# Macaron layer (experts, state-space mixer, experts): two layer-norm operations go from VectorE to GpSimd, and expert outputs are added in pairs on GpSimd before TensorE turns them

**Profile.** One profiled execution on the slowest core, in us unless ns is written; L12 is line 12 of the kernel. 1 busy time (PEld: TensorE's weight loads), 2 busy tenths in 40 slices (PEclk: granted clock), 3 DMA queues, 4 the chain that ended last, 5 costly groups with the idle time before them and its releaser, 6 DMA issues.

```text
span 532.2 us, 6152 instructions
## 1 busy us (share of the span) xinstructions
PE 496.9 (93%) x1825; PEld 304.6 (57%) x1825; DVE 367.5 (69%) x626; ACT 337.6 (63%) x532; POOL 267.6 (50%) x198
## 2 busy tenths in 40 slices
PE   3999998999899999899999687999997999999997
PEld 2666655656565556466456354465664666666664
DVE  2343134498799799999899999898979989331102
ACT  3464449866579986567996466878655666344442
POOL 2200220285783589757739964666978674520000
PEclk9999999899999999999999979899998999999999
DMA  7830010768984858969895676879768997006100
GB/s 235 233 129 1 0 42 11 271 195 250 266 185 94 208 154 268 245 135 207 180 264 212 164 159 136 189 156 302 255 144 203 251 273 150 1 0 187 33 0 22
DMA packets 33086, 85.25 MB, mean 160 GB/s; under 512 B 4134, under 2 KB 12764, under 8 KB 33052
## 3 DMA queue, kind: packets, MB, share of 16 engines
q1 hardware_dynamic: 25564, 57.58, 34.0%
q0 software_dynamic: 7488, 27.27, 26.2%
HBM read 56.13 MB, written 1.44 MB: 108 GB/s over the span
## 4 chain that ended last, share of the span: by engine, by line
PE 56%; DVE 15%; issue 13%; ACT 8%; POOL 4%; DMA 3%; DVEq 0%; POOLq 0%; ACTq 0%
PE ye_ps L536 26%; PE z_ps L525 21%; DVE d_ps L708 8%; PE yt_ps L545 3%; DVE read L721 3%; POOL inject L355 2%; DMA y_odd<-read 2%; ACT d_ps L475 2%; ACT hid L414 2%; DMA u<-read 1%; PE side_ps L504 1%; PE side_ps L573 1%; DVE y_part L673 1%; PE side_ps L583 1%; ACT L443 1%
## 5 line engine op out<-in xcount | busy, mean ns | idle before, releaser
L536 PE MATMUL ye_ps<-hid,w 128*128 128x512 f32 x512 | 265.2, 600 | 3.8 <-DVE y_part L673 3.8
L414 ACT ACTIVATE hid<-z_ps,vec_cols 128x512 f32<-128x512 f32 x256 | 171.3, 683 | 101.0 <-PE z_ps L525 100.1
L355 POOL TENSOR_TENSOR inject<-dtu,b_bc 128x1024 f32<-128x1024 f32 x64 | 160.1, 2596 | 44.3 <-DVE dtu L703 35.1
L525 PE MATMUL z_ps<-f_xhi,w_hi 128*128 128x512 f32 x256 | 175.3, 685 | 4.3 <-ACT hid L414 3.8
L708 DVE TENSOR_TENSOR_SCAN d_ps<-d_ps,inject 128x512 f32<-128x512 f32 x128 | 154.4, 1221 | 12.8 <-ACT d_ps L475 10.3
L475 ACT ACTIVATE d_ps<-xpad,a_neg 128x512 f32<-128x512 f32 x128 | 87.0, 688 | 62.5 <-DVE read L721 57.3
L536 PEld LDWEIGHTS ye_ps<-hid,w 128*128 128x128 f32 x512 | 97.1, 190 | 28.6 <-issue 4.5
L673 DVE SCALAR_TENSOR_TENSOR y_part<-ye_ps,vec_cols,mask_bc 128x512 f32<-128x512 f32 x64 | 47.3, 742 | 90.7 <-PE ye_ps L536 67.7
L525 PE MATMUL z_ps<-f_xlo,w_hi 128*128 128x512 f32 x256 | 102.7, 401 | 0.1
L525 PE MATMUL z_ps<-f_xhi,w_lo 128*128 128x512 f32 x256 | 101.6, 397 | 0.0
L721 DVE TENSOR_TENSOR read<-d_ps,c_bc 128x512 f32<-128x512 f32 x120 | 80.5, 685 | 10.5 <-DMA u<-read 1.9
(11 more groups left out here) (101 smaller groups left out, 337.5 us busy)
## 6 DMA issues: line engine op xcount, KB each, us to landing
mask_bc<-mask_dram SPq DMA_DIRECT2D x32, 512.0 KB, 7.1
b_bc<-bc_dram SPq DMA_DIRECT2D x32, 512.0 KB, 5.6
c_bc<-bc_dram SPq DMA_DIRECT2D x32, 512.0 KB, 6.0
u<-read POOLq DMA_DIRECT2D x28, 512.0 KB, 6.1
y_odd<-read POOLq DMA_DIRECT2D x24, 512.0 KB, 6.6
w<-in_L_ffn_W_dram SPq DMA_DIRECT2D x4, 512.0 KB, 6.8
b_bc<-in_L_ffn_W_dram SPq DMA_DIRECT2D x6, 256.0 KB, 5.8
xres<-in_L_attn_x_dram SPq DMA_DIRECT2D x4, 256.0 KB, 5.3
```

The source lines that it names most:

```text
L355: nc.gpsimd.tensor_tensor(inject[:, n % NINJ, :, :], dtu[:, m % 2, :, :], bcast, ALU.mult).then_inc(m_inject, 1)
L414: nc.scalar.activation(hid[:, n % NHB, :], z_ps[n % 2][:, :], ACT.Relu, bias=vec_cols[:, i:i + 1]).then_inc(f_relu, 1)
L525: mm = nc.tensor.matmul(z_ps[n % 2][:, :], w[:, i // HT, cols], v[:, g % 2, :], start=(k == 0), stop=(k == 2))
L536: nc.tensor.matmul(ye_ps[e % 2][:, :], w2[:, e % E, ht, :], hid[:, v % NHB, :], start=(ht == 0), stop=(ht == HT - 1)).then_inc(f_down, 1)
```

**Old kernel.**

- time, median of 3 runs: 533.67 us (532.51 to 535.59)
- profiled execution, own time: 533.99 us
- its span: 532.2 us
- granted clock of TensorE, mean: 0.984
- TensorE matmul busy: 496.9 us, 93%
- VectorE (DVE) busy: 367.5 us, 69%
- ScalarE (ACT) busy: 337.6 us, 63%
- GpSimd (POOL) busy: 267.6 us, 50%
- chain that ended last, by engine: PE 56%, DVE 15%, issue 13%, ACT 8%, POOL 4%, DMA 3%

**Reference program.**

```python
def ffn(x, W_gate, W1, b1, W2, b2):
    gate = einsum('bsd,de->bse', x, W_gate)
    kth = top_k(gate, 2)[0][..., -1:]
    mask = softmax(where(gate >= kth, gate, -inf), axis=-1)
    h = relu(einsum('bsd,edh->bseh', x, W1) + b1)
    y = einsum('bseh,ehd->bsed', h, W2) + b2
    return (y * mask[..., None]).mean(axis=-2)

def mixer(x, ...):          # state-space mixer, 256 channels, 16 states
    ...
    state = exp(dt * a) * state + dt * b * u     # scan over the 512 positions
    y = sum over states of state * c
    y = (y + D_param * u) * silu(z)
    return y @ out_proj_w

x = x + 0.5 * ffn(layernorm(x), ...)
x = x + mixer(layernorm(x), ...)
x = x + 0.5 * ffn(layernorm(x), ...)
```

**Change tried.** Three things change. VectorE no longer makes variance plus epsilon and the negated mean; GpSimd adds epsilon itself ahead of the power, and subtracts the mean. A new step of GpSimd, pair, adds the scaled outputs of two experts in place in y_part, and the step tr of TensorE turns that sum, four transposes for two experts; the last pair of pass 0 and the last pair of pass 7 are not added by GpSimd, and TensorE turns both of their members. The ring y_part has four buffers in place of two. The order strings of all engines are new; they are cut here. The new pair steps are the letter g in GpSimd's string; there are 32 tr steps where there were 64.

```diff
@@ -58,7 +58,6 @@
 
         f_stat = sb("f_stat", [P, TT, 6])
         f_mv = sb("f_mv", [P, TT, 2])
-        f_var = sb("f_var", [P, TT])
         f_rstd = sb("f_rstd", [P, TT])
         f_xT = sb("f_xT", [P, T])
         f_norm = f_xT[:, :].rearrange("p (t d) -> p t d", d=D)
@@ -76,11 +75,11 @@
         mask_bc = sb("mask_bc", [P, E, T])
         NHB = 4
         hid = sb("hid", [P, NHB, T])
-        y_part = sb("y_part", [P, 2, T])
+        NYP = 4
+        y_part = sb("y_part", [P, NYP, T])
 
         m_stat = sb("m_stat", [P, TT, 6])
         m_mv = sb("m_mv", [P, TT, 2])
-        m_var = sb("m_var", [P, TT])
         m_rstd = sb("m_rstd", [P, TT])
         m_xhi = sb("m_xhi", [P, T], f32r)
         m_xlo = sb("m_xlo", [P, T], f32r)
@@ -136,7 +135,7 @@
         f_mturned, f_mcopied = sem("f_mturned"), sem("f_mcopied")
         mask_out, mask_in = sem("mask_out"), [sem(f"mask_in{c}") for c in range(E // 2)]
         f_up, f_relu, f_down = sem("f_up"), sem("f_relu"), sem("f_down")
-        f_scaled, f_acc, f_epi = sem("f_scaled"), sem("f_acc"), sem("f_epi")
+        f_scaled, f_paired, f_acc, f_epi = sem("f_scaled"), sem("f_paired"), sem("f_acc"), sem("f_epi")
 
         m_ln, m_pow, m_normed = sem("m_ln"), sem("m_pow"), sem("m_normed")
         m_turned, m_hi, m_lo = sem("m_turned"), sem("m_hi"), sem("m_lo")
@@ -161,7 +160,7 @@
 
         STEPS = dict(
             sp=dict(a="mask_out", b="mask_in", c="bc_out", d="b_in", e="c_in", f="store"),
-            pool=dict(a="norm", b="mnorm", c="inject", d="sum", e="gather", f="join"),
+            pool=dict(a="norm", b="mnorm", c="inject", g="pair", d="sum", e="gather", f="join"),
             act=dict(a="w1_high", b="xcopy", c="vec", d="gexp", e="maskT", f="relu", g="mixer_weights", h="m_xhi", i="evac",
                      j="tap0", k="silu_u", l="silu_z", m="proj", n="dtlin", o="exp", p="log", q="skip", r="decay0", s="decay1"),
             pe=dict(a="turn", b="vec", c="gate", d="mask", e="unit", f="tr", g="mturn", h="inproj", i="xproj", j="dtproj",
@@ -171,28 +170,28 @@
 
         ORDER = dict(
...
 
 
         def steps(engine):
@@ -242,6 +241,17 @@
             if s_ % 2 == 0:
                 return m_even, 16 * (EVENS * m + s_ // 2 + 1)
             return m_odd, 16 * (ODDS * m + (s_ - 1) // 2)
+
+        PER = E // 2
+        APART = (PER - 1, PER * PASSES - 1)
+        PAIRED = [k for k in range(PER * PASSES) if k not in APART]
+
+        def freed(n):
+
+            k = n // 2
+            if n % 2 == 0 or k in APART:
+                return f_acc, k + 1
+            return f_paired, PAIRED.index(k) + 1
 
         def head_bank(st, n):
             if side_bank(st, n):
@@ -326,22 +336,29 @@
             nc.gpsimd.memset(xpad[:, :, :, 0:TAPS - 1], 0.0).then_inc(const_set, 1)
             pool.wait_ge(const_set, 2)
 
-            def normalise(src, mv, var, rstd, norm, ln, power, norm_free, normed, n):
-                pool.wait_ge(ln, 3 * n + 3)
-                nc.gpsimd.tensor_tensor(rstd[:, :], var[:, :], neg_half[:, :], ALU.pow).then_inc(power, 1)
-                pool.wait_ge(power, n + 1)
+            def normalise(src, mv, rstd, norm, ln, power, norm_free, normed, n):
+                pool.wait_ge(ln, 2 * n + 2)
+                nc.gpsimd.tensor_scalar(rstd[:, :], mv[:, :, 1], EPS, None, ALU.add).then_inc(power, 1)
+                pool.wait_ge(power, 2 * n + 1)
+                nc.gpsimd.tensor_tensor(rstd[:, :], rstd[:, :], neg_half[:, :], ALU.pow).then_inc(power, 1)
+                pool.wait_ge(power, 2 * n + 2)
                 if n > 0:
                     pool.wait_ge(norm_free, n)
                 for t in range(TT):
                     ins = nc.gpsimd.tensor_scalar(norm[:, t, :], src[:, t, :], mv[:, t, 0:1], rstd[:, t:t + 1],
-                                                  ALU.add, ALU.mult)
+                                                  ALU.subtract, ALU.mult)
                 ins.then_inc(normed, 1)
 
             for st, n in steps("pool"):
+                if st == "pair":
+                    k = PAIRED[n]
+                    first, second = y_part[:, 2 * k % NYP, :], y_part[:, (2 * k + 1) % NYP, :]
+                    pool.wait_ge(f_scaled, 2 * k + 2)
+                    nc.gpsimd.tensor_tensor(first, first, second, ALU.add).then_inc(f_paired, 1)
                 if st == "norm":
-                    normalise(xres[:, n % B, :, :], f_mv, f_var, f_rstd, f_norm, f_ln, f_pow, f_gated, f_normed, n)
+                    normalise(xres[:, n % B, :, :], f_mv, f_rstd, f_norm, f_ln, f_pow, f_gated, f_normed, n)
                 if st == "mnorm":
-                    normalise(xres[:, n, :, :], m_mv, m_var, m_rstd, m_norm, m_ln, m_pow, m_dt, m_normed, n)
+                    normalise(xres[:, n, :, :], m_mv, m_rstd, m_norm, m_ln, m_pow, m_dt, m_normed, n)
                 if st == "inject":
                     m, pair = n // S, n // 2
                     if n >= NINJ:
@@ -536,14 +553,20 @@
                     nc.tensor.matmul(ye_ps[e % 2][:, :], w2[:, e % E, ht, :], hid[:, v % NHB, :],
                                      start=(ht == 0), stop=(ht == HT - 1)).then_inc(f_down, 1)
                 if st == "tr":
-                    e = n % E
-                    pe.wait_ge(f_scaled, n + 1)
-                    if e == 0 and n > 0:
-                        pe.wait_ge(f_epi, n // E)
-                    for t in range(TT):
-                        cols = slice(t * P, (t + 1) * P)
-                        mm = nc.tensor.matmul(yt_ps[:, cols], y_part[:, n % 2, cols], ident[:, :], is_transpose=True,
-                                              start=(e == 0 and t == 0), stop=(e == E - 1), skip_group_check=True)
+                    at = n % PER
+                    parts = (2 * n, 2 * n + 1) if n in APART else (2 * n,)
+                    if at == 0 and n > 0:
+                        pe.wait_ge(f_epi, n // PER)
+                    if n in PAIRED:
+                        pe.wait_ge(f_paired, PAIRED.index(n) + 1)
+                    for i in parts:
+                        if n in APART:
+                            pe.wait_ge(f_scaled, i + 1)
+                        for t in range(TT):
+                            cols = slice(t * P, (t + 1) * P)
+                            mm = nc.tensor.matmul(yt_ps[:, cols], y_part[:, i % NYP, cols], ident[:, :], is_transpose=True,
+                                                  start=(at == 0 and t == 0), stop=(at == PER - 1 and i == parts[-1]),
+                                                  skip_group_check=True)
                     mm.then_inc(f_acc, 1)
                 if st == "mturn":
                     pe.wait_ge(m_normed, n + 1)
@@ -594,21 +617,18 @@
 
         @block.vector
         def _(dve):
-            def variance(src, stat, mv, var, ln, normed, n):
+            def variance(src, stat, mv, ln, normed, n):
                 if n > 0:
                     dve.wait_ge(normed, n)
                 nc.vector.memset(unused[:, :], 0.0)
                 for t in range(TT):
                     ins = nc.vector.bn_stats(stat[:, t, :], src(t))
                 ins.then_inc(ln, 1)
-                dve.wait_ge(ln, 3 * n + 1)
+                dve.wait_ge(ln, 2 * n + 1)
                 nc.vector.memset(unused[:, :], 0.0)
                 for t in range(TT):
                     ins = nc.vector.bn_aggr(mv[:, t, :], stat[:, t, :])
                 ins.then_inc(ln, 1)
-                dve.wait_ge(ln, 3 * n + 2)
-                nc.vector.tensor_scalar(var[:, :], mv[:, :, 1], EPS, None, ALU.add)
-                nc.vector.tensor_scalar(mv[:, :, 0], mv[:, :, 0], -1.0, None, ALU.mult).then_inc(ln, 1)
 
             def per_token(v, j):
                 return v[:, :, j:j + 1].to_broadcast([P, TT, E])
@@ -631,7 +651,7 @@
                         dve.wait_ge(ld_x[n], 16)
                     else:
                         dve.wait_ge(m_epi, n - B + 1)
-                    variance(lambda t: xres[:, n % B, t, :], f_stat, f_mv, f_var, f_ln, f_normed, n)
+                    variance(lambda t: xres[:, n % B, t, :], f_stat, f_mv, f_ln, f_normed, n)
                 if st == "xlow":
                     dve.wait_ge(f_hi, n + 1)
                     dve.wait_ge(f_copied, n + 1)
@@ -668,16 +688,16 @@
                     dve.wait_ge(f_down, HT * (n + 1))
                     if e % 2 == 0:
                         dve.wait_ge(mask_in[e // 2], 16 * (n // E) + 16)
-                    if n >= 2:
-                        dve.wait_ge(f_acc, n - 1)
-                    nc.vector.scalar_tensor_tensor(out=y_part[:, n % 2, :], in0=ye_ps[n % 2][:, :], scalar=b2_cols[:, e:e + 1],
+                    if n >= NYP:
+                        dve.wait_ge(*freed(n - NYP))
+                    nc.vector.scalar_tensor_tensor(out=y_part[:, n % NYP, :], in0=ye_ps[n % 2][:, :], scalar=b2_cols[:, e:e + 1],
                                                    in1=mask_bc[:, e, :], op0=ALU.add, op1=ALU.mult).then_inc(f_scaled, 1)
```

(32 more changed lines are left out.)

**Predicted.** TensorE was taken to set the pace, sharing the limit with VectorE in the middle. From 533.7 us, 13.2 for halved turning came off and 1 for delays by GpSimd's additions was added: 521.5 us, range 514 to 530.

**Outcome.** New time over old: 0.983, so faster.

The changed kernel takes 525.84 us (median of 4 runs, 524.14 to 527.29) against 533.98 us for the kernel before (4 runs, 532.51 to 535.59): ratio 0.983, 95% interval 0.980 to 0.986. It is 8.1 us faster where 12.2 were forecast; the time lies inside the range of 514 to 530.

What follows compares the result with a forecast made beforehand.

Steps and rivals of the forecast that it cites:

- TensorE bounds the kernel where only experts run: Expert-only stretches: TensorE busy almost without a gap, 39.81 of 40 us at 40 to 80 us; halved turning gives about 5 us.
- 8 us of the turning in the middle: Middle of the span, VectorE and TensorE sharing the limit: halved turning saves 8 us there if VectorE lets it through.
- 14.3 us of VectorE's operations: Layer norms, nearly all in the middle: moving variance and sign operations relieves VectorE of 14.3 us, more than TensorE's reduction there.
- The additions: GpSimd's 30 pair additions: 1.3 us each, 39 us in all, some 24 in the middle, held by its idle time.
- one gain, 13.2 us: TensorE's turning of expert outputs: 30 of 64 steps go at 0.44 us each, nearly all counted as saved time.
- 1 us against it: GpSimd's additions wait in order for VectorE, ahead of injections for the scans: 1 us of delay allowed.
- The way to the other side: At 280 to 320 us additions on nearly full GpSimd delay injections, scans and TensorE: 540 us; chance of slower 0.07.

**Why the prediction was right, and which steps of it failed.**

**The measured cause.** The change made the kernel 8.1 us faster (525.84 against 533.98 us), and the part of it that the runs show as a cause is the halved turning on TensorE. Two kernels with the changed norms, ring and orders, and with the gate reading PSUM, differed only in the turning and the additions that it needs: with 136 transposes and the additions the median was 527.04 us, with 256 transposes and no additions 538.1 us, and their times do not overlap (526.1 to 528.2, 531.7 to 541.1). The size of its share stays open, between the 5.2 us of the two traced executions (spans 524.2 and 529.4 us, the latter from the shortest of ten) and the 11.1 us of the medians. Between the kernel before and the changed one TensorE's busy time fell by 12.1 us and its idle time rose by 2.4, which gives the 9.7 us between their spans.

The moved 128x4 operations have no gain shown in the form that the change gives them. Moved alone in the kernel before they made it 3.7 us slower (538.49 against 534.81 us) with the subtracting form, and 6.7 us faster (528.69 against 535.35) with the adding form. The parts don't add up, as each one changes which short VectorE operation meets which product on GpSimd.

**TensorE bounds the kernel where only experts run: right.** One turning step is 0.44 us before and after. With 256 transposes the last two passes lasted 526.2 - 424.2 = 102.0 us, with 136 and the additions 520.9 - 422.2 = 98.7. The difference of 3.3 us is the 7 steps gone there times 0.44, 3.1. In pass 0 it is 1.1 us for 3 steps, where 1.3 were due.

**8 us of the turning in the middle: this step failed, as far as traces show.** In the same pair of runs the lead was 1.1 us after pass 0 and 2.0 after pass 5, so the 20 steps of the middle passes, 8.8 us of TensorE's time, gave 0.9. The prediction took an engine that is busy over nine tenths of the time for the one that sets the pace all along. The saved time turned into idle time: from the end of pass 1 to that of pass 5 TensorE worked 262.1 of 280.5 us with 256 transposes and 254.6 of 279.2 with 136, so its idle time went from 18.4 to 24.6 us, while VectorE worked 252 and 254 us. A second pair, without additions on either side and with two 128x32 operations of VectorE's gate step held by GpSimd for over 5 us in each, gave more, a lead of 0.6 us after pass 0 and of 5.6 after pass 5; but its traces are of the longest of four executions and the shortest of ten, and its medians are only 4.4 us apart (542.9 and 538.47 us). So the middle gave 0.9 to 5.0 us in traces, less than the 8 counted; the untraced, longer executions with 256 transposes may have lost more.

**14.3 us of VectorE's operations: the size was misread.** The prediction took 1.2 us for each by the mean. The median was 170 ns, and three of eight were held for up to 4.69 us while GpSimd ran its products. The busy sum was right, its nature wrong: only a hold in the chain pays. One was, at 299.9 us, with TensorE idle for 4.66 us behind it. With the operations moved alone and the orders kept, the stage around it, from the end of pass 3 to that of pass 4, went from 87.9 to 85.7 us (subtracting form) and 84.6 (adding form), so 2.2 to 3.3 us came of it. In the changed kernel that stage took 82.9 us, but with 36 matmuls fewer in it and with more idle time of TensorE, 11.3 us for 9.4; the new orders have a part in it that was not separated.

**The additions: 1.3 us each estimated, 1.5 measured, and their cost was not what was thought.** They were counted at 1 us in sum for delays. Left out altogether, with the halved turning kept, the kernel took 538.47 us, 12.6 more than with them. That is no price of the additions; what changed is the phase, the time at which each engine comes to its steps. Without two of them GpSimd reached its products 2.3 us earlier, at the time at which VectorE began a 128x32 operation of the gate on two SBUF tiles, and held it for 5.97 us; a second operation of the gate was held for 5.30. From the end of pass 2 to that of pass 3 TensorE then was idle for 11.6 us in place of 2.7, and ran at a mean granted clock of 0.92 in place of 1.00. When the first of the two, and the comparison behind it, read from PSUM, the same kernel took 529.8 us. The same edit on the changed kernel, which had no hold there, gave nothing (527.04 us). What the additions cost free of such holds was not measured.

**What the prediction did not see at all: subtract for add.** The diff swaps one operation of GpSimd's normalising instruction, and 452 ns became 791, 16 us more over 48 instructions. With the layer norms alone moved, the subtracting form took 538.49 us and the adding one 528.69. Traces show the start of that (the first matmul of the experts at 11.46 in place of 10.42 us, the end of pass 0 at 74.4 in place of 72.0); the rest of the 9.8 us stays open. In the changed kernel the form worked the other way: with the adding form nine of ten executions took 533.4 to 539.3 us, and the traced one, of 535.05 us, had both gate operations held, for 5.99 and 6.51 us. So it is not shown that the subtracting form took anything from the gain of the change; it belongs to the phase in which the gate meets no product.

**The number was in part luck.** The sum had one gain, 13.2 us, and 1 us against it. The turning gave 5.2 us in the clean traces, the norms' move had no term though it moved the time by -6.7 or +3.7 us when made alone, and in the changed kernel's trace the gate's two operations happen to miss GpSimd's products. With the norms taken back (537.58 us), the additions left out (538.47) or the adding form (535.07), the traces have both held, and the medians lie above the range's 530 us.

**The way to the other side** that was named, GpSimd too full at 280 to 320 us, did not come: GpSimd worked 38.04 of 40 us there, and TensorE's busy time rose by 2.6 us in that window. The danger was the product meeting a short operation. With the norms taken back to VectorE in the changed kernel a norm's operation was held for 3.92 us and the gate's two for 5.39 and 6.51 us, and it cost 11.7 us. The stage with the gate's two holds grew by 13.5 us, so the cost is theirs and not that of the norms' operations.

The Trainium skill, "SBUF — State Buffer", section "Who interferes with whom", says that a VectorE instruction with two SBUF inputs contends with a GpSimd instruction that reads SBUF, that tensor_scalar can contend through its two-port mode, and that one with at most one SBUF input outside those modes does not. The traces agree: 5.97 us with both inputs in SBUF and 0.19 with one in PSUM, and 4.69 for a tensor_scalar. The same page of the Trainium skill has the loser blocked for the whole instruction; here it was blocked for two in a row in both cases. One row does not fit the rule for two SBUF inputs: in the changed kernel the gate's shift took 0.24 us at 222.95 us while GpSimd was normalising on SBUF tiles.

What stays open: how much of the gain the new orders and the ring have by themselves was not separated, as no run changed them alone; and what the turning is worth between 5.2 and 11.1 us.

**What to carry to other kernels.**

Before taking a group's mean for a price, look at its minimum, median and maximum: here a mean of seven times the median was a few holds, and they moved with the phase of another engine. Where GpSimd works through long products on SBUF, let VectorE's short operations read one operand from PSUM where they can, and measure a change of work under that, since 2.3 us of phase decided 8.7 us here. Before an A/B result is put down to the work that changed, list the held operations of both traces. A busy share over 90% does not make an engine the pace of every stage; price saved work stage by stage.

**What the runs showed of the hardware.**

- A VectorE operation of 0.19 us on two SBUF tiles was held for 5.97 us, a tensor_scalar of 0.17 us for 4.69. It does not get its turn between GpSimd's products: each of these two sat through two products in a row, and ended with the last of them.
- The hold began before the product: VectorE's shift started at 222.82 us, while GpSimd was issuing DMAs (222.25 and 222.93), and the product started at 223.49. Beside one such issue alone the shift passed in 0.19 us (335.25 us in the changed kernel).
- A hold costs more than the wait. After the gate's two holds TensorE did the same 222 or 223 matmuls of the stage in 68.84 us of busy time in place of 63.32, at a mean granted clock of 0.92 in place of 1.00. Between 230 and 240 us of that run, behind a wait of 5.48 us, the granted clock was 0.66, in part at the lower of its two levels (1.2 and 2.4 GHz); in the changed kernel it was 1.00 there.
- Longer operations are held too: a convolution step of 128x512 on SBUF tiles, 0.74 us in the median, took 5.74 us.
- GpSimd's tensor_scalar on 128x128 took 447 to 463 ns in the median as add and multiply, 790 to 792 as subtract and multiply. A 128x4 one takes 0.23 us, so negating the mean first is far cheaper.
- GpSimd's addition of 128x512 takes 1.27 us where VectorE is light and up to 2.2 in the middle.
